# Value matmuls of four attention steps and the ones matmuls in one group, behind the natural scores

## The edit

`attend` takes a list of steps in place of the number of a pair of steps. Value matmuls are issued at steps 3, 7, 11, ... 59, 61, 63, four steps in one group as a rule, where they were issued two steps at a time at each odd step. The ones matmuls stand directly behind a value group, one step earlier than before. Value and ones groups stand behind the natural scores of their step, where they stood ahead of them. The waits on `av_done` count the new groups.

```diff
-        SUMS_AT = {16 * g + 16 + 8 * part: (g, part) for g in range(2 * NG) for part in range(2)}
+        VALUES_AT = {3: [0, 1], **{m: [m - 5, m - 4, m - 3, m - 2] for m in range(7, 60, 4)}, 61: [58, 59], 63: [60, 61]}
+        LAST_VALUES = [62, 63]
+        SUMS_AT = {8 * g + 7 + 4 * part: (g, part) for g in range(2 * NG - 1) for part in range(2)}
+        VALUE_GROUPS = [*VALUES_AT.values(), LAST_VALUES]
+        def values_done(step):
+            return next(n for n, steps in enumerate(VALUE_GROUPS) if step in steps) + 1
...
-                def attend(quad):
-                    for hp, kt in PAIRS[2 * quad:2 * quad + 2]:
+                def attend(steps):
+                    for m in steps:
+                        hp, kt = PAIRS[m]
...
-                            if m % 2 == 1 and m >= 3:
-                                attend((m - 3) // 2)
-                            if 2 * m in SUMS_AT:
-                                add_keys(*SUMS_AT[2 * m])
...
                                 pe.matmul(s_banks(b + rel, pair)[0][e][:], r(stack[0:96, 0, h % RING, (s + e) * P:(s + e + 1) * P]),
                                           r(stack[0:96, 1, h % RING, :]), start=True, stop=True).then_inc(s_ready, 1)
+                        if 0 in live and tau % 2 == 0:
+                            if m in VALUES_AT:
+                                attend(VALUES_AT[m])
+                            if m in SUMS_AT:
+                                add_keys(*SUMS_AT[m])
...
                             if m >= PRING:
                                 hp, kt = PAIRS[m - PRING]
-                                wait(act, av_done, (m - PRING) // 2 + 1)
+                                wait(act, av_done, values_done(m - PRING))
```

## The computation

```
q, k, v = heads of (xn @ w + b)                     # 16 heads of 32
scores  = einsum('bhqd,bhkd->bhqk', q, k) / sqrt(32)
attn    = softmax(scores)
out     = einsum('bhqk,bhkd->bhqd', attn, v)
```

## Baseline

| what | before |
|---|---|
| time, median of 3 runs (range) | 435.88 us (434.2 to 436.19) |
| span of the profiled execution, slowest core | 437.0 us |
| TensorE busy | 422.4 us, 97% |
| VectorE / ScalarE / GpSimd busy | 56% / 43% / 32% |
| exponentials (ScalarE) | 116 x 594 ns |
| value matmuls, first to last start | 61.0 to 244.5 us |
| TensorE busy, 60:80, 80:100, 100:140 us | 19.73, 19.17, 39.10 us |
| TensorE busy, 140:180, 180:220, 220:260 us | 40.00, 39.44, 38.32 us |

### Profiler output for the unedited kernel

How to read it: one execution, slowest core, us unless ns; L and a number is a source line. 1 busy time by engine, 2 the same in 40 slices (tenths; PEclk the granted TensorE clock), 3 DMA queues, 4 the chain that set the end, 5 groups by cost and what they waited for, 6 DMA issues and landing times.

```text
span 437.0 us, 7448 instructions; the slowest of 8 cores (434.1 to 437.0 us)
## 1 busy us (share of the span) xinstructions
PE 422.4 (97%) x2098; PEld 299.5 (69%) x2098; DVE 246.3 (56%) x404; ACT 189.6 (43%) x325; POOL 140.8 (32%) x121
## 2 busy tenths in 40 slices
PE   5989999999999999999999999999999999999997
PEld 5667866544565656665554488888888888888885
DVE  4468645467465756666683883444355675554423
ACT  1262336666465545343587933122147323333310
POOL 4045048444334354644637504000511111110000
PEclk9898899999999999999999998999999889999999
DMA  7957767305033363313315245112122543331002
GB/s 159 337 181 176 176 172 172 81 1 128 18 75 74 73 171 72 74 35 85 77 48 170 74 146 192 49 51 93 49 81 80 165 158 97 96 99 48 0 1 96
DMA packets 23351, 45.15 MB, mean 103 GB/s; under 512 B 3472, under 2 KB 3600, under 8 KB 23312
## 3 DMA queue, kind: packets, MB, share of 16 engines
q1 hardware_dynamic: 23312, 44.68, 36.6%
HBM read 29.92 MB, written 2.10 MB: 73 GB/s over the span
## 4 chain that ended last, share of the span: by engine, by line
PE 87%; issue 3%; DVE 3%; ACT 2%; DMA 2%; POOL 2%; SPq 0%; ACTq 0%; DVEq 0%; POOLq 0%
PE ps L539 19%; PE st_pair L669 10%; PE s_pair L669 10%; PE ps L467 8%; PE s_pair L590 8%; PE ps L503 7%; PE st_pair L573 6%; PE ps L477 5%; PE ps L420 5%; PE ps L520 3%; DMA xz<-x_part 1%; POOL y_sums L1177 1%; PE ps L442 1%; PE ps L546 1%; PE st_pair L590 1%
## 5 line engine op out<-in xcount | busy, mean ns | idle before, releaser
L1013 DVE TENSOR_REDUCE neg_max<-s_pair 128x1 f32<-128x512 f32 x120 | 77.1, 684 | 59.5 <-PE s_pair L590 59.1
L826 ACT ACTIVATE probs<-st_pair 128x512 f32<-128x512 f32 x116 | 62.8, 594 | 50.3 <-PE st_pair L573 49.7
L1177 POOL TENSOR_TENSOR x_sums<-probs 128x512 f32<-128x512 f32 x32 | 41.5, 1318 | 94.5 <-ACT probs L826 91.6
L876 ACT ACTIVATE hid_full<-ps,vec 128x512 f32<-128x512 f32 x32 | 21.9, 685 | 69.7 <-PE ps L539 67.6
L1096 DVE CAST hid<-hid_full 128x512 fp32r<-128x512 f32 x32 | 14.2, 445 | 64.9 <-PE s_pair L669 63.7
L669 PE MATMUL st_pair<-w_ring,hid 128*128 128x512 f32 x192 | 50.0, 396 | 0.0
L669 PE MATMUL s_pair<-w_ring,hid 128*128 128x512 f32 x192 | 49.7, 395 | 0.0
L539 PE MATMUL ps<-xnT,w_ring 128*128 128x512 f32 x192 | 48.8, 400 | 0.0
L539 PE MATMUL ps<-attnT,w_ring 128*128 128x512 f32 x192 | 47.0, 395 | 0.0
L1177 POOL TENSOR_TENSOR y_sums<-probs 128x512 f32<-128x512 f32 x32 | 42.6, 1352 | 8.4 <-ACT probs L826 5.8
L590 PE MATMUL s_pair<-stack 96*128 96x512 f32 x120 | 42.9, 436 | 0.8 <-DVE neg_max L1013 0.6
(11 more groups left out here) (155 smaller groups left out, 568.7 us busy)
## 6 DMA issues: line engine op xcount, KB each, us to landing
stack<-staging SPq DMA_DIRECT2D x84, 128.0 KB, 2.3
raw_high<-w SPq DMA_DIRECT2D x32, 256.0 KB, 2.9
raw<-w SPq DMA_DIRECT2D x31, 256.0 KB, 2.8
wt_raw_attn<-wt_attn SPq DMA_DIRECT2D x4, 512.0 KB, 10.4
xz<-x_part SPq DMA_DIRECT2D x2, 1024.0 KB, 9.7
wt_raw_ffn<-wt_ffn SPq DMA_DIRECT2D x4, 512.0 KB, 7.3
stack<-staging_second SPq DMA_DIRECT2D x12, 128.0 KB, 5.9
xz<-x_part SPq DMA_DIRECT2D x2, 512.0 KB, 6.2
```

The costliest lines, as they stand in the source:

```text
L826: act.activation(probs[:, 2 * (m % PRING) + e, :], ST[e][:], ACT.Exp, scale=SCALE).then_inc(full_done, 1)
L876: act.activation(hid_full[:, i % 2, :], HB[i % 2][:], ACT.Gelu, bias=vec[:, col["b1"] + i % KF:col["b1"] + i % KF + 1]).then_inc(gelu_done, 1)
L1013: dve.tensor_reduce(neg_max[:, h // 2 % 2, h % 2, s + e:s + e + 1], s_banks(bb, (SUB * h + s) // 2)[1][:, e, :], AX.X, ALU.max, negate=Tru ...
L1177: pool.tensor_tensor(y_sums[:, e, :] if y else x_sums[:, part, e, :], probs[:, 2 * (first % PRING) + e, :], probs[:, 2 * (second % PRING) ...
```

## Forecast, written ahead of the run

The prediction took TensorE to bound the attention steps from 60 to 260 us: 436 - 8.4 (passages saved) + 2.5 (given back) is about 430 us, range 426.5 to 434.5, faster 0.78.

## Timing with the edit

The kernel now needs 1.9% more time.

| | before | changed |
|---|---|---|
| time, median | 436.03 us (434.2 to 436.21) | 443.73 us (439.85, 443.73, 446.3) |
| ratio to before, 95% interval (the two medians divide to 1.018) | | 1.0188 [1.0147, 1.0229] |
| spans of the eight cores, profiled execution | 434.1 to 437.0 us | 435.3 to 442.2 us |
| the 57 attention steps 0 to 56, by core | 180.8 to 181.1 us | 183.7 to 190.2 us |
| from there to the end, by core | 206.2 to 207.3 us | 204.0 to 204.2 us |

The account below looks back on a forecast made before the run.

Parts of the forecast that it names:

- The price of a passage: On TensorE around a ones group: going from whole-array matmuls to 32-column ones and back costs 0.10 + 0.09 + 0.11 = 0.3 us.
- 28 saved passages: In the attention loop, 31 value and 14 ones groups become 17 groups, so 28 switches of matmul kind go: about 8.4 us.
- What the change takes off TensorE's stream comes off the end: Attention steps, 60 to 260 us: TensorE is nearly always busy, so its savings shorten the kernel unless it is made to wait.
- The give-back: Attention steps with only two score pairs: VectorE's two maxima outlast TensorE's work, returning 2 to 3 us in all.
- bare steps: Attention steps without projections, turns or a group: about eight, 0.94 us of TensorE against 1.37 us of VectorE, 0.3 to 0.4 us lost each.
- The strongest way to the other side: VectorE paces all some 45 natural pairs without a group, 0.37 us each: 17 us lost, about 444 us; chance of slower 0.07.

## Looking back

### Why the prediction was wrong

**Main cause.** The time got worse because the ones groups (the matmuls that sum over the keys) were moved out of steps that TensorE does not set, where they cost little, into steps that TensorE sets, where they cost 0.83 to 0.87 us in ten of the thirteen. With this move alone, on the kernel before, the kernel took 445.01 us, 2.4% more than before; with only this move taken back, the change's loss shrank from 1.9% to 0.8%. The two parts do not add up: the ones alone cost 2.4%, the larger value groups and the new order 0.8%, all together 1.9%.

**The price of a passage was right.** The forecast of about 430 us took 28 saved passages off the time and gave some 2.5 us back. It read 0.3 us for a passage, that is for going from whole-array matmuls to 32-column ones and back. In the changed kernel, three groups of work pay one passage: in steps 47 to 49 a value group, a ones group and a value group became one group in step 47; steps 48 and 49 got 1.20 and 1.15 us shorter and step 47 got 1.71 us longer, which leaves 0.65 us for two passages. The Trainium skill, TensorEngine Tiling (Array Packing), Key Properties, says that changing the tiling mode drains TensorE. The 0.3 us on this trace is in keeping with that, though no run here shows the drain itself.

**"What the change takes off TensorE's stream comes off the end" failed.** It was argued from a TensorE that is busy 97% and waits only 3 to 4 us in the whole stretch. But those were the waits with the groups in place. In step 40, one of those that lost their ones, two exponentials, a head's copy and the copy of the maxima's row keep ScalarE going for 1.86 us without a pause; TensorE's scores and the ones group filled about 2.1 us. Removing the ones left a step of 1.86 us. In ten of the 13 steps that lost their ones, TensorE of the slowest core now waits, for ScalarE in nine (0.20 to 1.37 us, once 3.21 us) and for VectorE in one (0.96 us). Summed over the steps, these 13 groups gave back 3.9 us, not the 15 us that as many steps set by TensorE would have; and where they went, the steps are 10.3 us longer than in the kernel that has only the ones put back (22.3 us against 12.0 us over the kernel before). Moving the head copies one step on, with TensorE's work unchanged, cut step 40 from 1.86 to 1.47 us, and five others by 0.21 to 0.54 us: ScalarE set them. The page Perfetto Trace Analysis of the Trainium skill, Optimization Strategy, says "Sometimes, kernels have multiple regimes, where the most-contended engine changes over time"; this trace agrees, with regimes of a single step.

**The give-back was mis-sized and put on the wrong engine.** The prediction gave 2 to 3 us to VectorE's maxima in bare steps, at 0.3 to 0.4 us a step (its own figures, 1.37 less 0.94 us, make 0.43). TensorE's waits for the maxima come to 0.4 us in the changed kernel. On its slowest core it waits some 17 us in all, of that 5.6 us for an accumulator bank that the row's copy on ScalarE frees, 3.4 us for exponentials, 2.9 us for the transfer of the row. Putting the merged groups ahead of the natural scores again left the loss as it was (ratio 1.0193 against 1.0188). In that run, and where the ones alone were moved, it is the turn of the maxima that waits for VectorE, 3.1 us: which link of the hand-over TensorE waits for depends on the order, the loss does not. The strongest way to the other side, VectorE pacing every bare step, had the right sign and the wrong engine; that its 444 us meets the measured 443.73 us is chance.

**Values in groups of four bring nothing either.** With the ones back in their steps, the attention steps sum to what they were before (-0.1 us by the medians over the cores, -0.9 us on the three best cores), where fourteen passages of 0.3 us should have brought 4.2 us. Why the steps gave back so little stays open. That kernel was still 0.8% slower, for two reasons that its trace shows. Behind the steps TensorE waits 1.8 us on every core for FFN weights that VectorE prepares, a wait that the kernel before does not have. And stretches at half the granted clock came on four cores in step 15 (4.92 us in place of 3.26 us) and on six behind the steps (206 us to the end in place of 204.4 us). The cores whose mean granted clock was 0.999 or more took 432.7 us (median of 4), against 431.8 us (median of 27) in executions of the kernel before; two such cores in the trace need 0.9 us less for the steps and wait 1.8 us more behind them. The rest of the 0.8% goes with the clock.

**The spread between cores was not foreseen.** The attention steps took 180.8 to 181.1 us on every core before, 183.7 to 190.2 us after. Some of the waits that now show end on transfers, and these differ by core (step 5 takes 1.46 to 4.94 us); the kernel's time is that of the slowest core. Cores of the changed kernel with a mean granted clock of 0.999 or more took 435.7 us (median of 8): 3.9 us over the 431.8 us before, half of what the kernel lost. On the slowest core ScalarE stood 4.43 us for transfers out of the staging tile, TensorE behind it 3.21 us at step 36:

```profile
164.46 0.69 ACT L762 ACTIVATE staging<-ps,vec 128x512 fp32r<-128x512 f32 x1 [4.43 <-DMA stack<-staging]
166.56 2.90 PE L478 MATMUL ps<-xnT,w_q 128*128 128x512 f32 x6 [3.21 <-ACT rows L816]
```

The clock adds to it; these windows show it (us, PE, PEld, DVE, ACT, POOL, granted clock, DMA share, GB/s):

```profile
160.00:165.00 5.00, 3.34 (x25) 1.07 (x17) 0.55 (x1) 0.57 (x2) 0.00 (x0) 1.00 0.70 193
165.00:172.00 7.00, 5.45 (x13) 4.32 (x14) 3.73 (x6) 3.06 (x7) 3.08 (x3) 0.52 0.08 30
```

The mean granted clock is 1.00 up to 165 us and 0.52 in the 7 us from there, that is 1.2 GHz in place of 2.4 GHz for nearly all of them; the fall begins while TensorE stands still. The Trainium skill, TensorE: Matmul & The Clock Gate, What's actually happening, says that the gate follows how busy the array has been; the fall in that wait agrees.

### What to carry to other kernels

Before taking work off the busiest engine, ask of the very step that holds it what the next engine, or the hand-over that comes next, needs for that step: if that is as long, the work is free where it stands, and moving it to a step that the busy engine sets makes the kernel slower. A count of saved passages is only worth what the steps that lose them can give back; sum the per-step lengths, not the engine's busy time. Few waits in a trace tell that work and latency are matched, not that nothing waits behind it.

### What was not expected of the hardware

The clock fell on some cores and not on others behind the same waits: with only the ones put back, two waits of 0.30 and 0.17 to 0.18 us around a pair of score matmuls stand ahead of step 15 on all eight cores of one execution; on four of them a fall to 0.50 followed, which stretched a value group from 1.92 to 3.42 us on the slowest core, and on the four others the granted clock stayed at 1.00. What decides it was not found. Groups of 32-column matmuls ran on into one another, values into ones, at 0.435 us a round with no pause.
